# A transformer block on one core: the turn from one batch to the next, rebuilt

## The chip, the cores and the metric

One core of one Trainium2 chip runs the whole program. The metric is device time in microseconds (us) of one execution, lower is better. The core has five engines, each with a queue of its own that runs in order: PE (TensorE: matrix products and transposes), DVE (VectorE), ACT (ScalarE), POOL (GpSimd) and SP (SyncE, which issues every DMA of this kernel). They meet only at semaphores.

## The reference, cut to what matters

A conditioned block for 4 batches of 1,024 tokens and 512 channels, 16 heads of 32 channels, float32:

```
mod = silu(c) @ ada_w.T + ada_b          # shift, scale, gate for attention and for the MLP
h = layernorm(x) * (1 + scale_msa) + shift_msa
x = x + gate_msa * (softmax(mask(q k^T / sqrt(32))) v @ proj_w.T + proj_b)
h = layernorm(x) * (1 + scale_mlp) + shift_mlp
x = x + gate_mlp * (gelu(h @ fc1_w.T + fc1_b) @ fc2_w.T + fc2_b)
```

The gates are rows of 512 channels that differ by batch; the middle x, after attention, is called x1 below.

## The kernel before, in words

The work is cut into 16 steps n = 4b + g: batch b, and group g of four heads (128 channels). A step computes Q and K (line 1121), transposes V (1127), then 32 score tiles by query (1243; DVE takes each row's maximum at 933, ACT the exponentials at 671), then the same 32 tiles by key (1257; ACT at 680). Between the key tiles PE weighs V with the probabilities (`weigh`, 1204) into the PSUM tile `tail`; DVE divides into `attn_ch` (968). The products of a group with `w_proj` (`project`, 1098) are summed into `attn_acc` by DVE (`add_projection`, 838). From n = 4 on, a step also carries a quarter of the MLP of the batch before: `fc1` (1042) ahead of the scores, `fc2` pieces (1075) between them. Four such quarters stand alone after step 15; this is called the tail.

MLP products are made of high and low halves of the operands: DVE or ACT writes the rounded half (`w_hi`, `h2_hi`, `u_hi`), POOL the rest (`w_lo` at 506, `h2_lo` at 521, `u_lo` at 514).

A *turn* is what lies between the last weigh of a batch's last group (steps 3, 7, 11, 15) and the steady run of `fc1` products of its MLP. In it, in this order: the batch's last projection (all 8 token tiles), `fc1_high` (819), `attn_acc * gate1` (786), plus x (791), row statistics (738), normalisation (756), transposes (1031), scale and shift (562, 564), the two halves of h2 (590, 781, 521). Q and K of the next step run on PE beside it; the mask of K (851) and the copy of V (877) stand on DVE behind the second half's statistics.

The order on SP matters too. In the last step of batch b (b >= 1) the finished batch b-1 is gated and added on DVE (786, 791), SP stores it, refills `mlp_acc`, waits for the store, reloads x and `gate1` for the turn (453, 454), and then issues `w_proj` for the step's own projection:

```
                if known(g, G - 1):
                    sp.dma_start(x_next[:, :, :], row_block(x, b)).then_inc(x_again, 16)
                    sp.dma_start(gate1[:, :], gate_dram[bass.ds(b, 1), 0:C].broadcast_to((P, C))).then_inc(x_again, 16)
                if not known(g, 0):
                    sp.wait_ge(proj_full, TT * n)
                    sp.dma_start(w_proj[:, :], at(wproj, g)).then_inc(wproj_loaded, 16)
```

Batches 1 and 2 are two passes of one loop in the program; steps 0 to 3 stand ahead of it and batch 3 behind it.

## Time and profile before

| | us |
|---|---|
| median of 3 runs | 2418.0 |
| the three runs | 2418.0, 2418.69, 2408.97 |
| the profiled execution, device time | 2408.94 |
| its span in the trace | 2407.1 |

The profiled execution is as long as the fastest of the three. Its span and device time differ by 1.8 us. PE is busy for 90% of the span, ACT 58%, PE's weight loads 53%, DVE 52%, POOL 19%; the mean granted TensorE clock is 0.948 of full speed.

### The profile page before, as it was taken

How to read it: one execution, taken by the hardware profiler on the slowest of the kernel's cores; microseconds unless marked ns; L12 is line 12 of the kernel's file. 1: busy time of each engine (PE TensorE's matmuls, PEld its weight loads, DVE VectorE, ACT ScalarE, POOL GpSimd, SP SyncE). 2: the span in 40 equal slices, each digit the busy share in tenths (PEclk: the TensorE clock that was granted, in tenths of full speed). 3: DMA queues.
4: the chain of work that ended last, by engine and by line, in shares of the span. 5: the costliest groups of instructions: out<-in, count | busy, mean ns of one | idle time of the engine just before them, and what ended most of it. 6: DMA issues, size and time to landing. Idle time of an engine off the chain costs nothing.

```text
span 2407.1 us, 25935 instructions
## 1 busy us (share of the span) xinstructions
PE 2161.1 (90%) x8800; PEld 1278.4 (53%) x8800; DVE 1256.8 (52%) x1780; ACT 1404.4 (58%) x1979; POOL 458.1 (19%) x331
## 2 busy tenths in 40 slices
PE   7888888879999999968999999977999999994999
PEld 5433334347374646536556564735646374642777
DVE  4617256487262636747436274737727262556334
ACT  3657585857566574736838384763847566582211
POOL 0000000032121203014040312105121121203542
PEclk9888999989999999989999999988999999896999
DMA  7311202142311204044130303136030211332110
GB/s 245 104 32 41 66 5 68 45 123 53 99 38 32 74 5 131 29 147 127 37 83 24 83 23 85 58 115 157 20 84 19 69 37 35 111 68 69 53 52 35
DMA packets 60114, 167.34 MB, mean 70 GB/s; under 512 B 8424, under 2 KB 10984, under 8 KB 55152
## 3 DMA queue, kind: packets, MB, share of 16 engines
q1 hardware_dynamic: 60016, 166.08, 25.2%
q8 instruction: 56, 0.92, 0.2%
q14 instruction: 42, 0.34, 0.0%
HBM read 99.97 MB, written 14.70 MB: 48 GB/s over the span
## 4 chain that ended last, share of the span: by engine, by line
PE 66%; DVE 13%; ACT 8%; issue 7%; DMA 3%; SPq 1%; POOL 0%; DVEq 0%; ACTq 0%; POOLq 0%
PE tail L1075 12%; PE tail L1042 11%; PE pair L1257 9%; PE tail L1204 9%; PE pair L1121 7%; PE pair L1243 7%; DVE neg_max L933 6%; ACT probs L680 4%; PE pair L1042 4%; PE pair L1098 4%; ACT pair L671 3%; DVE x_next L791 2%; PE tail L1068 2%; DMA w_proj<-in_wproj 2%; DVE attn_acc L786 1%
## 5 line engine op out<-in xcount | busy, mean ns | idle before, releaser
L933 DVE TENSOR_REDUCE neg_max<-pair 128x1 f32<-128x1024 f32 x512 | 608.7, 1218 | 69.2 <-PE pair L1243 58.6
L671 ACT ACTIVATE pair<-pair,neg_max 128x1024 f32<-128x1024 f32 x512 | 557.4, 1089 | 117.1 <-DVE neg_max L933 107.6
L680 ACT ACTIVATE probs<-pair 128x1024 f32<-128x1024 f32 x512 | 493.2, 1022 | 88.8 <-PE pair L1257 44.5
L1243 PE MATMUL pair<-k_st,q_st 97*128 97x512 f32 x1024 | 385.3, 461 | 69.7 <-ACT pair L671 49.3
L506 POOL TENSOR_TENSOR w_lo<-w_raw,w_hi 128x512 fp32r<-128x512 f32 x112 | 147.7, 1351 | 1151.8 <-DVE fc_bias L820 1098.3
L1257 PE MATMUL pair<-q_st,k_st 99*128 99x512 f32 x1024 | 334.9, 448 | 21.7 <-ACT probs L680 16.0
L1257 PEld LDWEIGHTS pair<-q_st,k_st 99*128 99x128 f32 x1024 | 180.2, 200 | 248.3 <-ACT probs L680 168.3
L1243 PEld LDWEIGHTS pair<-k_st,q_st 97*128 97x128 f32 x1024 | 189.9, 196 | 216.0 <-ACT pair L671 137.7
L1204 PE MATMUL tail<-probs,v_tok 128*32 128x512 f32 x2048 | 278.1, 622 | 9.1 <-ACT probs L680 9.1
L1121 PE MATMUL pair<-h,w_qkv 128*128 128x512 f32 x512 | 223.7, 595 | 1.4 <-issue 1.4
L826 DVE CAST u_hi<-u_full 128x512 fp32r<-128x512 f32 x128 | 76.8, 604 | 252.1 <-ACT u_full L599 227.5
L514 POOL TENSOR_TENSOR u_lo<-u_full,u_hi 128x512 fp32r<-128x512 f32 x128 | 167.3, 1311 | 216.3 <-DVE u_hi L826 216.3
L968 DVE TENSOR_TENSOR attn_ch<-tail,den_bc 128x512 f32<-128x512 f32 x32 | 22.1, 692 | 334.5 <-PE tail L1204 334.1
L599 ACT ACTIVATE u_full<-tail,fc_bias 128x512 f32<-128x512 f32 x96 | 66.1, 689 | 220.7 <-PE tail L1042 220.6
L1121 PEld LDWEIGHTS pair<-h,w_qkv 128*128 128x128 f32 x512 | 96.2, 190 | 128.5 <-issue 128.5
L1098 PE MATMUL pair<-w_proj,attn_ch 128*128 128x512 f32 x208 | 104.2, 639 | 38.7 <-DMA w_proj<-in_wproj 36.8
L1068 PE MATMUL tail<-h,w_qkv 128*128 128x512 f32 x256 | 132.7, 603 | 2.6 <-ACT h L562 1.7
L1042 PE MATMUL tail<-h_hi,w_lo 128*128 128x512 f32 x384 | 112.8, 416 | 22.3 <-POOL h_lo L521 22.3
L639 ACT ACTIVATE q_hi<-qf 128x1024 fp32r<-128x1024 f32 x16 | 16.9, 1058 | 180.5 <-DVE qf L851 180.5
L843 DVE TENSOR_TENSOR mlp_acc<-tail,mlp_acc 128x512 f32<-128x512 f32 x128 | 87.6, 684 | 52.0 <-PE tail L1075 51.6
L528 POOL TENSOR_TENSOR q_lo<-qf,q_hi 128x1024 fp32r<-128x1024 f32 x16 | 39.1, 2442 | 375.2 <-ACT q_hi L639 375.2
L1042 PE MATMUL tail<-h_lo,w_hi 128*128 128x512 f32 x384 | 107.1, 401 | 0.0
(119 smaller groups left out, 2532.8 us busy)
## 6 DMA issues: line engine op xcount, KB each, us to landing
w_raw<-in_wfc SPq DMA_DIRECT2D x16, 1026.0 KB, 5.0
x_next<-in_x SPq DMA_DIRECT2D x8, 2048.0 KB, 8.4
q_st<-q_hi SPq DMA_DIRECT2D x128, 128.0 KB, 4.7
k_st<-k_hi SPq DMA_DIRECT2D x128, 128.0 KB, 2.9
w_raw<-in_wfc SPq DMA_DIRECT2D x16, 1024.0 KB, 5.5
w_qkv<-in_wqkv SPq DMA_DIRECT2D x17, 769.5 KB, 4.4
attn_acc<-in_proj_b SPq DMA_DIRECT2D x4, 2048.0 KB, 15.4
mlp_acc<-in_fc_b SPq DMA_DIRECT2D x4, 2048.0 KB, 22.8
```

The costliest lines, as they stand in the source:

```text
L514: nc.gpsimd.tensor_tensor(u_lo[:, j, cols], u_full[:, i % 4, :], u_hi[:, j, cols].bitcast(F32), ALU.subtract).then_inc(u_ready, 1)
L671: nc.scalar.activation(dst[:, :], dst[:, :], ACT.Exp, bias=neg_max[:, t:t + 1], accum_out=den[:, t:t + 1]).then_inc(exp_done, 1)
L680: nc.scalar.activation(probs[:, (kt % 2) * HG + h, :], place(units, "key", j)[:, :], ACT.Exp).then_inc(exp_done, 1)
L933: nc.vector.tensor_reduce(neg_max[:, t:t + 1], place(units, "score", t)[:, :], AX_X, ALU.max, negate=True).then_inc(neg_max_ready, 1)
L1042: last = nc.tensor.matmul(dst, w[:, (k * JT + j) * P:(k * JT + j + 1) * P], h[:, k, half * N:(half + 1) * N], start=a == 0 and k == 0, sto ...
L1068: last = nc.tensor.matmul(tail[:, place * N:(place + 1) * N], w_qkv[:, (2 * KT + k) * P:(2 * KT + k + 1) * P], h1[:, k, half * N:(half + 1 ...
L1075: last = nc.tensor.matmul(tail[:, half * N:(half + 1) * N], u[:, j, tt * P:(tt + 1) * P], w[:, j * C:(j + 1) * C], start=term == 0 and j = ...
L1098: nc.tensor.matmul(full, attn_ch[:, tt * P:(tt + 1) * P], w_proj[:, :], start=True, stop=True).then_inc(proj_full, 1)
L1121: last = nc.tensor.matmul(pair[i][:, half * N:(half + 1) * N], w_qkv[:, (i * KT + k) * P:(i * KT + k + 1) * P], h1[:, k, half * N:(half + ...
L1204: last = nc.tensor.matmul(tail[h * HD:(h + 1) * HD, half * N:(half + 1) * N], v_tok[:, kt, h * HD:(h + 1) * HD], probs[:, (kt % 2) * HG + ...
L1243: last = nc.tensor.matmul(dst[:, half * N:(half + 1) * N], q_st[0:MAX_ROW, h, qt * P:(qt + 1) * P], k_st[0:MAX_ROW, h, half * N:(half + 1) ...
L1257: last = nc.tensor.matmul(dst[:, half * N:(half + 1) * N], k_st[0:MAX_ROW + 2, h, kt * P:(kt + 1) * P], q_st[0:MAX_ROW + 2, h, half * N:(h ...
```

## The change

- **Gate folded.** POOL multiplies `w_proj` by the gate row after each load (`gate_projection`), so that the projection comes out gated.
- **Sums begun from x.** `attn_acc` is loaded with x, and POOL adds the row gate times `proj_b` (`start_sums`; the row is made once, stored to `bias_dram` and broadcast into `row2`). After the last projection `attn_acc` is x1: the gating and the sum with x in the turn are gone, and so are the reload of x and of `gate1` in the last step.
- **Last projection laced.** It moves from the end of the last step into the next one, between Q and K on PE (`last_projection`), with the sums, the statistics and scale and shift on DVE around it (`last_projection_and_norm2`). ACT normalises (`normalize2`), even tiles of h2 are finished by ACT, odd ones by DVE; the first `fc1` product takes its low term of h2 last.
- **Half of Q early.** The first half of the next step's Q is put ahead of the last weigh of every step but the last (`Q_EARLY_AFTER`).
- **Moved to other places.** `w_proj` is loaded in the middle of its step. `fc1_high` and the low half of its weights are made at the end of the step before. The gating of the finished batch moves from DVE to POOL (`finish`); the refill of `mlp_acc` waits until the result is stored. The mask rows on ACT go from the turn to between the GELUs, one head at a time.

The core of the diff:

```diff
-PROJ_PAIR = (0, 1, 2, 1)
+Q_PAIR, K_PAIR, V_PAIR = 2, 0, 1
+Q_EARLY_AFTER = 30
...
-            sp.dma_start(attn_acc[:, :, :], proj_b.broadcast_to((P, TT, C))).then_inc(acc_loaded, 16)
+            sp.dma_start(attn_acc[:, :, :], row_block(x, 0)).then_inc(acc_loaded, 16)
...
+            def load_rows(b):
+
+                sp.dma_start(gate1[:, :], gate_dram[bass.ds(b, 1), 0:C].broadcast_to((P, C))).then_inc(gate1_loaded, 16)
+                sp.dma_start(row2[:, :], bias_dram[bass.ds(b, 1), :].broadcast_to((P, C))).then_inc(bias_loaded, 16)
+
+            def load_wproj(n, g):
+
+                sp.wait_ge(proj_full, TT * n)
+                sp.dma_start(w_proj[:, :], at(wproj, g)).then_inc(wproj_loaded, 16)
...
                 stack_q(n)
                 if ln2 is not None:
-                    sp.wait_ge(x1_ready, 2 * b)
-                    sp.dma_start(row_block(x1_dram, ln2), x_next[:, :, :]).then_inc(x1_stored, 16)
+                    sp.wait_ge(proj_added, TT * G * b)
+                    sp.dma_start(row_block(x1_dram, ln2), attn_acc[:, :, :]).then_inc(x1_stored, 16)
...
                 sp.dma_start(w_qkv[:, :], at(wqkv, g + 1)).then_inc(wqkv_loaded, 16)
                 if ln2 is not None:
-                    sp.wait_ge(h2_ready, TT * b)
-                    sp.dma_start(attn_acc[:, :, :], proj_b.broadcast_to((P, TT, C))).then_inc(acc_loaded, 16)
+
+                    sp.wait_ge(x1_stored, 16 * b)
+                    sp.dma_start(attn_acc[:, :, :], row_block(x, b)).then_inc(acc_loaded, 16)
+                    sp.wait_ge(wproj_gated, G * b)
+                    sp.wait_ge(acc_ready, b)
+                    load_rows(b)
...
                     sp.wait_ge(norm_t[0], TT * ln1 + TT)
                 if fin is not None:
+                    sp.wait_ge(acc_ready, b + 1)
                     sp.dma_start(x_next[:, :, :], row_block(x1_dram, fin)).then_inc(x1_again, 16)
-                    sp.dma_start(gate2[:, :], gate_dram[bass.ds(fin, 1), C:2 * C].broadcast_to((P, C))).then_inc(x1_again, 16)
+                    sp.dma_start(row2[:, :], gate_dram[bass.ds(fin, 1), C:2 * C].broadcast_to((P, C))).then_inc(x1_again, 16)
                 if m is not None:
                     load_next_fc1(m, g)
+                    load_wproj(n, g)
                 if known(n, 0):
...
-                    if not last_batch:
-                        sp.dma_start(x_next[:, :, :], row_block(x, b + 1)).then_inc(x_loaded, 16)
+                if m is None and not known(n, 0):
+                    load_wproj(n, g)
+                if ln2 is not None and not last_batch:
+                    sp.wait_ge(h2_ready, TT * b)
+                    sp.dma_start(x_next[:, :, :], row_block(x, b + 1)).then_inc(x_loaded, 16)
                 if fin is not None:
                     sp.wait_ge(final_ready, b)
...
+                    sp.dma_start(row_block(out, fin), mlp_acc[:, :, :]).then_inc(out_stored, 16)
+                    sp.wait_ge(out_stored, 16 * b)
                     sp.dma_start(mlp_acc[:, :, :], fc2_b.broadcast_to((P, TT, C))).then_inc(mlp_acc_loaded, 16)
-                    sp.wait_ge(out_stored, 16 * b)
-                if known(g, G - 1):
-                    sp.dma_start(x_next[:, :, :], row_block(x, b)).then_inc(x_again, 16)
-                    sp.dma_start(gate1[:, :], gate_dram[bass.ds(b, 1), 0:C].broadcast_to((P, C))).then_inc(x_again, 16)
...
+            def start_sums(b):
+
+                pool.wait_ge(acc_loaded, 16 * (b + 1))
+                pool.wait_ge(bias_loaded, 16 * (b + 1))
+                for t in range(TT):
+                    done = nc.gpsimd.tensor_tensor(attn_acc[:, t, :], attn_acc[:, t, :], row2[:, :], ALU.add)
+                done.then_inc(acc_ready, 1)
+
+            def gate_projection(n, b):
+
+                pool.wait_ge(wproj_loaded, 16 * (n + 1))
+                pool.wait_ge(gate1_loaded, 16 * (b + 1))
+                nc.gpsimd.tensor_tensor(w_proj[:, :], w_proj[:, :], gate1[:, :], ALU.mult).then_inc(wproj_gated, 1)
+
+            def finish(b):
+
+                pool.wait_ge(x1_again, 32 * b)
+                pool.wait_ge(fc2_added, TT * G * b)
+                for t in range(TT):
+                    done = nc.gpsimd.tensor_tensor(mlp_acc[:, t, :], mlp_acc[:, t, :], row2[:, :], ALU.mult)
+                done.then_inc(mlp_gated, 1)
+                pool.wait_ge(mlp_gated, b)
+                for t in range(TT):
+                    done = nc.gpsimd.tensor_tensor(mlp_acc[:, t, :], mlp_acc[:, t, :], x_next[:, t, :], ALU.add)
+                done.then_inc(final_ready, 1)
+
...
-                if m is not None:
-                    split_low(0, m)
                 pool.wait_ge(q_hi_ready, n + 1)
...
+                    start_sums(b)
+                gate_projection(n, b)
+                if fin is not None:
+                    finish(b)
+                if m is not None:
+                    split_low(0, m + 1)
+                elif known(g, G - 1):
+                    split_low(0, 0)
 
             loops(pool, step)
             m = (B - 1) * G
...
+            def normalize2(b, m):
+
+                act.wait_ge(w_ready, 2 * m + 1)
+                for part in range(2):
+                    standard_deviation(1, b, part)
+                    act.wait_ge(norm2_shift, 2 * b + part + 1)
+                    for t in range(TT)[token_tiles(part)]:
+                        nc.scalar.activation(x_next[:, t, :], attn_acc[:, t, :], ACT.Identity, bias=shift[:, t:t + 1],
+                                             scale=rstd[:, t:t + 1]).then_inc(norm_ready[1], 1)
+
...
-                    if ln2 is not None and i == 0:
-                        for t in range(TT // 2, TT, 2):
-                            evacuate(1, ln2, t)
+                    if mask_b is not None:
...
+            def mask_row_of_head(b, i):
...
+                if i < HG:
+                    done = nc.scalar.activation(k_st[MASK_ROW:MASK_ROW + 1, h, :], row, ACT.Copy, scale=NEG, bias=-NEG)
+                else:
+                    done = nc.scalar.activation(q_st[MASK_ROW:MASK_ROW + 1, h, :], row, ACT.Copy)
+                if h == HG - 1:
...
+            def last_projection_and_norm2(n, b):
+
+                add_projection(range(TT // 2), n, b, True)
+                variance2(b, 0)
+                add_projection(range(TT // 2, TT), n, b, True)
+                scale_and_shift2(b, 0)
+                variance2(b, 1)
+                scale_and_shift2(b, 1)
...
-                if m is not None:
-                    fc1_high(m)
-                if ln2 is not None:
-                    dve.wait_ge(x_again, 32 * b)
-                    dve.wait_ge(proj_added, TT * G * b)
...
                 if ln2 is not None:
-                    x1_and_statistics(ln2, 0)
-                    pick_mod(1, ln2)
-                    normalize(1, ln2, attn_acc, 0)
-                    gate_sum(attn_acc, gate1, x1_gated, 1)
-                    x1_and_statistics(ln2, 1)
+                    last_projection_and_norm2(n - 1, ln2)
...
-                if fin is not None:
-
-                    dve.wait_ge(x1_again, 32 * b)
-                    dve.wait_ge(fc2_added, TT * G * b)
-                    gate_sum(mlp_acc, gate2, mlp_gated)
                 dve.wait_ge(den_spread, n + 1)
                 nc.vector.tensor_copy(den_bc[:, :], place(units, "spread", 0)[:, :]).then_inc(den_bc_ready, 1)
-                if fin is not None:
-                    dve.wait_ge(mlp_gated, b)
-                    add_residual(mlp_acc, None, 0)
-                    add_residual(mlp_acc, final_ready, 1)
+                if m is not None:
+                    fc1_high(m + 1)
+                elif known(g, G - 1):
+                    fc1_high(0)
...
-                if known(g, G - 1):
-                    for j in range(TT // 2):
-                        add_projection((2 * j, 2 * j + 1), n, b, pair[PROJ_PAIR[j]])
...
-                for a, (w, h) in enumerate(((w_lo, h2_hi), (w_hi, h2_lo), (w_hi, h2_hi))):
+                for a, (w, h) in enumerate(((w_lo, h2_hi), (w_hi, h2_hi), (w_hi, h2_lo))):
+                    if a == 2 and h2_lo_at is not None:
+                        pe.wait_ge(h2_ready, h2_lo_at)
...
+            def last_projection(n):
+
+                pe.wait_ge(wproj_gated, n + 1)
+                for tt in range(TT):
+                    if tt >= 6:
+                        pe.wait_ge(proj_added, TT * n + tt - 5)
+                    project(n, (tt,), at_boundary=True)
...
+                if known(n, 0):
+                    pe.wait_ge(wq_scaled, 2)
+                    query_or_key(Q_PAIR, 0)
+                query_or_key(Q_PAIR, 1)
+                if ln2 is not None:
+                    last_projection(n - 1)
+                    pe.wait_ge(proj_added, TT * (n - 1) + 4)
+                for half in range(HALVES):
+                    query_or_key(K_PAIR, half)
...
                 if ln2 is not None:
-                    pe.wait_ge(attn_ready, HALVES * n)
                     pe.wait_ge(q_full_ready, HALVES * (n + 1))
                     for t in range(TT // 2):
                         transpose_tile(1, ln2, t)
-                    pe.wait_ge(h2_ready, TT * ln2 + TT // 2)
+                    pe.wait_ge(k_full_ready, HALVES * (n + 1))
+                    pe.wait_ge(v_ready, n + 1)
+                    for t in range(TT // 2, TT):
+                        transpose_tile(1, ln2, t)
+                    for odd in range(2):
+                        pe.wait_ge(h2_split[odd], TT // 2 * ln2 + TT // 4)
                 if m is not None:
                     pe.wait_ge(w_ready, 2 * m + 1)
                     pe.wait_ge(attn_ready, HALVES * n)
-                    fc1(m, 0)
+                    fc1(m, 0, h2_lo_at=TT * ln2 + TT // 2 if ln2 is not None else None)
...
+                if more:
+                    pe.wait_ge(wq_scaled, 2 * n + 4)
+                    pe.wait_ge(exp_done, 2 * TILES * n + TILES + Q_EARLY_AFTER)
+                    query_or_key(Q_PAIR, 0)
                 for half in range(HALVES):
                     weigh(TT - 1, half)
```

## Rows read from the trace of the kernel before

**Rows 1.** The page, chain that ended last: shares of the span by engine.

```profile
PE 66%; DVE 13%; ACT 8%; issue 7%; DMA 3%; SPq 1%; POOL 0%; DVEq 0%; ACTq 0%; POOLq 0%
```

**Rows 2.** The chain in order of time, merged: start us, us, what.

```profile
488.45 7.12 PE pair L1098 x16
...
930.58 2.80 PE tail L1042 x12
...
1028.73 7.63 SPq L454
1036.48 13.09 DMA w_proj<-in_wproj
1049.69 8.78 PE pair L1098 x16
```

**Rows 3.** Windows: stretch, its us, busy us per engine, granted clock, DMA share.

```profile
488.30:533.10 44.80, 32.52 (x103) 18.70 (x100) 41.24 (x65) 20.43 (x33) 17.49 (x10) 0.85 0.45 123
1037.10:1099.60 62.50, 34.51 (x103) 19.29 (x101) 41.35 (x64) 22.39 (x33) 17.50 (x10) 0.75 0.45 139
1605.30:1664.40 59.10, 34.55 (x101) 20.43 (x102) 42.02 (x67) 21.49 (x35) 17.68 (x11) 0.80 0.52 151
2164.20:2218.80 54.60, 17.41 (x53) 11.02 (x50) 34.77 (x62) 11.16 (x29) 14.77 (x9) 0.64 0.28 82
```

**Rows 4.** What PE waited for: us in total, times, longest us.

```profile
PE pair L1098 <- DMA w_proj<-in_wproj: 36.8, 3, 12.7
```

**Rows 5.** Timeline of PE, last weigh of step 5 and the Q and K behind it.

```profile
766.57 1.92 PE L1204 MATMUL tail<-probs,v_tok 128*32 128x512 f32 x16 [0.57 <-ACT probs L680]
768.42 14.00 PE L1121 MATMUL pair<-h,w_qkv 128*128 128x512 f32 x32
```

**Rows 6.** Groups of DVE by form: busy us, mean ns, idle before.

```profile
L838 DVE TENSOR_TENSOR attn_acc<-pair,attn_acc 128x512 f32<-128x512 f32 x104 | 71.0, 690 | 66.2 <-PE pair L1098 65.7
L738 DVE BATCH_NORM_STATS2 bn<-x_next 128x6 f32<-128x512 f32 x64 | 39.1, 680 | 4.5 <-DMA x_next<-in_x 4.3
L851 DVE SCALAR_TENSOR_TENSOR kf<-pair,w_qkv,mask_u 128x512 f32<-128x512 f32 x32 | 23.7, 750 | 55.0 <-PE pair L1121 54.7
L877 DVE COPY v_tok<-pair 128x1024 f32<-128x1024 f32 x16 | 19.6, 1222 | 1.6
L786 DVE TENSOR_TENSOR mlp_acc<-mlp_acc,gate 128x512 f32<-128x512 f32 x24 | 14.7, 676 | 0.0
L564 DVE TENSOR_SCALAR attn_acc<-pair,mod 128x128 f32<-128x128 f32 x32 | 10.9, 403 | 0.0
L747 DVE BATCH_NORM_AGGREGATE mean_var<-bn 128x2 f32<-128x6 f32 x64 | 5.5, 153 | 0.1
```

**Rows 7.** Groups of ACT by form, same columns.

```profile
L590 ACT ACTIVATE h_hi<-attn_acc 128x512 fp32r<-128x512 f32 x16 | 10.1, 630 | 0.5
```

**Rows 8.** Timeline of ACT in the first turn: an h2 tile to the next.

```profile
517.01 1.49 ACT L562 ACTIVATE attn_acc<-tail,mod 128x128 f32<-128x128 f32 x4
519.07 1.49 ACT L562 ACTIVATE attn_acc<-pair,mod 128x128 f32<-128x128 f32 x4
```

**Rows 9.** Groups of POOL by form, same columns.

```profile
L514 POOL TENSOR_TENSOR u_lo<-u_full,u_hi 128x512 fp32r<-128x512 f32 x128 | 167.3, 1311 | 216.3 <-DVE u_hi L826 216.3
L521 POOL TENSOR_TENSOR h_lo<-attn_acc,h_hi 128x512 fp32r<-128x512 f32 x32 | 43.8, 1374 | 59.8 <-ACT h_hi L590 40.9 <-DVE h_hi L781 18.9
```

**Rows 10.** The chain after step 7, where DVE starts the next step.

```profile
1058.65 3.87 issue
```

**Rows 11.** Timeline of DVE, the last MLP sum of step 7.

```profile
997.85 0.69 DVE L843 TENSOR_TENSOR mlp_acc<-tail,mlp_acc 128x512 f32<-128x512 f32 x1
```

**Rows 12.** DMA issues: KB each, median us to landing.

```profile
mlp_acc<-in_fc_b SPq DMA_DIRECT2D x4, 2048.0 KB, 22.8
out_x<-x_next SPq DMA_DIRECT2D x3, 2048.0 KB, 8.5
```

**Rows 13.** SP's own waits: us in total, times, longest us.

```profile
SPq L438 <- DVE max_rows L920: 571.6, 31, 36.4
```

More of the change, by code:

```diff
@@ L472, in _ @@
                 sp.wait_ge(final_ready, B - 1 + end)
-                sp.dma_start(row_block(out, B - 1)[:, first:end, :], x_next[:, first:end, :]).then_inc(out_stored, 16)
+                sp.dma_start(row_block(out, B - 1)[:, first:end, :], mlp_acc[:, first:end, :]).then_inc(out_stored, 16)
             sp.wait_ge(wqkv_loaded, 16 * (B * G + 1))
@@ L732, in pick_mod, with statistics @@
                 vecs = slice(2 * KT * which, 2 * KT * (which + 1))
+                if part is not None:
+                    vecs = slice((2 * which + part) * KT, (2 * which + part + 1) * KT)
                 nc.vector.tensor_copy(mod[:, vecs], mod_all[:, bass.ds(b, 1), vecs].rearrange("p o f -> p (o f)")).then_inc(mod_ready[which], 1)
-            def statistics(which, part=None):
+            def statistics():
+                for t in range(TT):
+                    last = nc.vector.bn_stats(bn6[:, t, :], x_next[:, t, :])
+                last.then_inc(norm_step, 1)
@@ new lines, in normalize1 @@
+            def normalize1(b):
+                for t in range(TT):
+                    last = nc.vector.bn_aggr(mean_var[:, t, :], bn6[:, t, :])
+                last.then_inc(var_ready[0], 1)
+                dve.wait_ge(std_ready[0], b + 1)
+                nc.vector.reciprocal(rstd[:, :], std[:, :]).then_inc(norm_step, 1)
+                dve.wait_ge(norm_step, 3 * b + 2)
+                nc.vector.scalar_tensor_tensor(out=shift[:, :], in0=mean_var[:, :, 0], scalar=-1.0, in1=rstd[:, :],
+                                               op0=ALU.mult, op1=ALU.mult).then_inc(norm_step, 1)
+                dve.wait_ge(norm_step, 3 * b + 3)
+                for t in range(TT):
+                    nc.vector.tensor_scalar(x_next[:, t, :], x_next[:, t, :], rstd[:, t:t + 1], shift[:, t:t + 1],
+                                            ALU.mult, ALU.add).then_inc(norm_ready[0], 1)
@@ L1032, in transpose_tile, with fc1 @@
                 last.then_inc(norm_t[which], 1)
-            def fc1(m, i, out=tail):
+            def fc1(m, i, out=tail, h2_lo_at=None):
                 j, half = i % JT, i // JT
@@ L1092, in fc2_alone, with project, query_or_key @@
                     fc2_term(tt, 2, u_lo, w2_hi, tt % 2)
-            def project(n, tiles, dst):
+            def project(n, tiles, at_boundary=False, beside_scores=False):
                 for tt in tiles:
                     pe.wait_ge(attn_ready, HALVES * n + tt // (TT // HALVES) + 1)
-                    full = tail[:, 0:N] if dst is None else dst[:, (tt % 2) * N:(tt % 2 + 1) * N]
+                    full = tail[:, 0:N] if beside_scores else proj_place(tt, at_boundary)
                     nc.tensor.matmul(full, attn_ch[:, tt * P:(tt + 1) * P],
                                      w_proj[:, :], start=True, stop=True).then_inc(proj_full, 1)
+            def query_or_key(place, half):
+                i = (Q_PAIR, K_PAIR).index(place)
+                for k in range(KT):
+                    last = nc.tensor.matmul(pair[place][:, half * N:(half + 1) * N], w_qkv[:, (i * KT + k) * P:(i * KT + k + 1) * P],
+                                            h1[:, k, half * N:(half + 1) * N], start=k == 0, stop=k == KT - 1)
+                last.then_inc(qkv_full, 1)
+            def last_projection(n):
[4 more added lines that the diff above has]
+                    project(n, (tt,), at_boundary=True)
             modulate_chunk(0)
```

256 lines of the change are left out of this document (110 added, 146 removed).

## The prediction

> **What bounds the kernel now.** I read the page first, then the chain of waits in order of time, and then cut the span at the ends of the last weighs. The chain is two thirds PE [rows 1], so inside a step little is to be had without less work on PE. The exceptions are the four turns. Measured from the end of the last weigh to where the `fc1` products run steadily, they take 44.8, 62.5, 59.1 and 54.6 us, and PE's granted clock falls to 0.64 to 0.85 in them [rows 3]. In the first turn PE goes from the weigh straight into the projection, 7.1 us. In the three later ones `w_proj` is not there: SP is still issuing the reload of `gate1` behind x, so the load starts late and lands 13.1 us later [rows 2]; PE waits 36.8 us for it in three waits [rows 4], and the cold projection takes 8.8 us [rows 2]. The rest of a turn is a chain of DVE and ACT operations, with Q, K and V beside it.
>
> **What goes.** First the wait for `w_proj`: it is loaded in the middle of the step, and nothing queued before it on SP depends on this step's end. SP now waits at the load for projections that were done before the scores. What stands behind it is the issue of the score maxima, and SP's slack there is 571.6 us in 31 waits, 18 us each [rows 13]. Second, the gate products and sums with x leave the turn. Third, `fc1_high` goes to the key tiles, where DVE waits.
>
> **The new turn.** I add it up from W, the end of the last weigh. Half of Q has been done. The other half costs 14.0 / 4 = 3.5 us [rows 5]. Projection tiles follow at 7.12 / 8 = 0.89 us [rows 2], so four are full at 7.1; the last of their sums (0.69 [rows 6]) ends at 7.8. DVE then does four statistics (4 x 0.68) and aggregates (4 x 0.15) [rows 6], to 11.1, adds the other four tiles (2.8), to 13.9, and makes scale and shift, to 14.3 with 0.4 as my estimate for the two tiny operations; ACT's square root falls beside the sums. The new normalisation on ACT has no row. The nearest is the 128x512 copy from SBUF, 0.63 us [rows 7]; the bounds I take are 0.5 (a tile of evacuation, 1.49 us, is three of them [rows 8]) and 0.7. ACT does the first four to 16.8. DVE's second half of statistics runs to 17.6, root, scale and shift to 18.3, ACT's last four to 20.8. Even tiles of h2 then come from ACT every 2.06 us [rows 8], at 22.9 and 24.9. Meanwhile PE has finished the projections at 10.6 and K at 17.6, which K's mask does not wait for; DVE masks K (1.5) and copies V (1.2) [rows 6], to 21.0, and its odd tiles (4 x 0.40 [rows 6] plus a copy of up to 0.63) end at 23.2 and 25.4. `fc1` starts its first product there and needs the low halves for its last third: POOL makes four at 1.37 us [rows 9] from 22.9 on, to 28.4. With a third of 2.80 us [rows 2] and 1.5 us for a PE that has idled (half of such a product again, at the lower clock level), the second `fc1` product starts at W + 30.8. The first one is done in it, as in the old turns of rows 3 but the last.
>
> W itself comes later. PE idles only 0.57 us before the last weigh [rows 5]; the early half of Q puts 3.5 us there, so W moves by 2.9 and the work behind it shrinks by 3.5. A turn thus ends 33.7 us after the old W, say 34. In an ordinary step, where Q and K run on PE right behind the weigh, the whole gain is 0.57 us; there are twelve such boundaries: 6.8 us.
>
> In the loop over the batches DVE stood 3.9 us at the turn after step 7 with nothing to wait for that the profile shows [rows 10]. The same jump back is in the new kernel, and now there is less waiting to hide it in, since the second half of Q takes only 3.5: I charge 3 us to that turn (bounds 0 and 3.9 from the row; it could also be more if transfers crowd it). The Trainium skill (Runtime: NRT & Kernel Launch, Instruction fetch mechanics) says that a taken branch out of the two pages held forces a fetch before the engine goes on. By that rule the 3 us stay; if the pause came from something the change removes, the total would be 3 us lower.
>
> The tail has no Q, K or V: four tiles summed at 4.3, statistics to 7.6, sums to 10.4, scale and shift 10.8, second half 14.8, ACT's last normalisation 17.3, first even tile 19.4, four low halves from there to 24.9, and 1 us for the clock: 26.
>
> | place | before | after | gain |
> |---|---|---|---|
> | turn after step 3 | 44.8 | 34 | 10.8 |
> | after step 7 | 62.5 | 37 | 25.5 |
> | after step 11 | 59.1 | 34 | 25.1 |
> | tail | 54.6 | 26 | 28.6 |
> | 12 boundaries | | | 6.8 |
>
> That is 96.8 us. The profiled execution took 2408.9 us of device time, so 2312. Two of the three runs were 9 us longer than it; the forecast is for executions like the profiled one, and the range covers the others.
>
> **What is costed at nothing, and its cover.** `finish` on POOL: the last MLP sum of step 7 is in at 998.5 [rows 11]. Sixteen operations at 1.31 us [rows 9] end at 1019.5, the low half of the `fc1` weights at 1025. ACT's normalisation waits for that, and needs it at W + 11 = 1051: 26 us of cover. If it were gone, each late microsecond would lengthen a turn by one. `start_sums` (8 operations, 10.5 us) lies in the score stage, where POOL is idle and DVE reads PSUM. The gating of `w_proj` is one operation, behind a load whose condition is met before the scores. K's low half comes at W + 31 (twice the columns of rows 9 behind the four at 28.4), its stacks behind it; `u_hi` waits for the stacks, and four buffers let four `fc1` products, 11 us, go on without it, to W + 42: at most 2 us. The mask rows (1,024 elements each, at most twice the 0.63 of 512 columns [rows 7]) fit between GELUs that follow `fc1` products 2.8 us apart [rows 2]. x loaded in place of the bias is as many bytes. The small loads and the product at the start are under 0.5 us.
>
> **Rivals.** *Late stacks* (0.13). The result is stored from 1019.5 on at the earliest, the store takes 8.5, and the refill of `mlp_acc` is now issued after it; before, the refill landed 22.8 us after its issue, beside the store [rows 12]. Taking 15 for it alone, it ends at about 1043, 3 us behind the new W of 1040, with weights, Q's stacks, the 2 MB store of x1 and K's stacks to follow in one queue. If K's stacks come 10 to 15 us late, `u_hi` and with it `fc1` stop, in three turns: 2340 to 2357. For it: the DMA share is already 0.45 to 0.52 in the turns [rows 3]. Against: K's stacks are not wanted before W + 42. POOL takes 1.94 times what DVE took for the same product (1.31 [rows 9] against 0.68 [rows 6]), and a slower `finish` is what would start this. The Trainium skill (GPSIMD Engine Reference, Elementwise — side-by-side cycle accounting) keeps "use DVE for elementwise" as its rule; by it the move is a loss wherever POOL is waited for.
>
> *More than I count* (0.10). Without the clock charges and the 3.9 us pause, with ACT at 0.5, and with the slower clock behind the late turns gone too: 2270 to 2292.
>
> *The stall only moves* (0.04). If the gated `w_proj` came as late as the ungated one did, 37 us return in three turns and PE cools again; with late stacks on top the total is within 0.5% of before. It needs POOL to reach the gating over 25 us late, and its queue before it is only `u_lo` and one split.
>
> *Slower* (0.05). SP now does three more things between the MLP weights and the maxima in a turn's step, and one in every other. If SP reached the issue of the maxima late, the key tiles would wait in all 16 steps. The point from which it decides is the 18 us of slack [rows 13] plus the gain, 97 / 16 = 6 a step: 24 us more blocking on SP in each step make the kernel slower, for instance 30 us give 2312 + 16 x 12 = 2504. The load of `w_proj` is 256 KB and its condition is met long before, so I see 3 to 8.
>
> **How the numbers follow.** My forecast, 2292 to 2335 around 2312, has 0.68. The range 2285 to 2348 leaves out about half of the late stacks, of the larger gain, and both cases above. A difference of 0.5%, 12 us, is about what a measurement of this kernel can tell from none (the three runs spread by 9.7): faster 0.91, same 0.04, slower 0.05.
>
> **What would show it.** Right: no wait of PE for the load of `w_proj`, or for its gating; about 31 us from W to the second `fc1` product at the first and third turn, 26 in the tail; POOL's second low split ended before W; a Q product ahead of the last weigh, and ordinary steps shorter by half a microsecond only. Wrong: ACT waiting for POOL before the normalisation; `u_hi` waiting for stacks beyond the sixth `fc1` product; SP reaching the maxima late; statistics or ACT's normalisation above 0.75 us each, which would be contention that I left out. The forecast fails most easily in the turn's sum, since each of its 30 us is a chain over four engines.

## The result, and the profile after

The changed kernel takes 2330.2 us (median of 4 runs, 2326.2 to 2332.0) against 2417.1 for the kernel before (2409.0 to 2418.7). The ratio is 0.9655, 95% interval 0.9636 to 0.9674. The profiled execution took 2326.2 (span 2324.4). Against the profiled one of before that is 82.7 us less, where 96.8 were forecast; by the medians it is 86.9. The median lies 18 us above the forecast of 2312, and 5 us below the upper end of its range.

The page after: busy time of PE, and the shares of the chain that ended last [rows 1].

```profile
PE 2158.1 (93%) x8800; PEld 1270.9 (55%) x8800; DVE 1177.0 (51%) x1673; ACT 1419.8 (61%) x1997; POOL 569.1 (24%) x427
PE 69%; issue 11%; DVE 9%; ACT 8%; POOL 3%; DMA 1%; SPq 0%; ACTq 0%; DVEq 0%; POOLq 0%
```

DMA went from 3% to 1% of the chain: the waits of `project` for `w_proj` [rows 4] have no row any more. "Issue" rose from 7% to 11%, but that is no pause of PE: the chain now runs along POOL in the first two turns, and four stretches of it (24.5, 14.4, 29.5 and 14.4 us) are time in which POOL stands idle between its operations there.

What PE waited for in the changed kernel (us in total, times, longest us), the rows that matter here:

```profile
PE pair L1166 <- issue: 8.1, 1, 8.1
PE tail L1103 <- ACT h_hi L656: 7.6, 3, 2.6
PE pair L1103 <- POOL h_lo L546: 6.7, 1, 6.7
PE pair L1319 <- ACT q_st L681: 3.9, 2, 1.9
```

In these rows the engine, tile and line that waited stand first, behind the arrow what ended the wait. The second and third row are the turns themselves, as the prediction adds them up. The first and the last are not in its sum at that size: 8.1 us of PE at its Q product after step 7 with nothing shown to wait for ("issue"), and the first score (L1319) that waits for a mask row written on ACT (L681).

The four turns after, from the end of the last weigh to the second `fc1` product (in the tail the first). The columns are those of rows 3:

```profile
488.59:518.22 29.63, 26.45 (x92) 14.95 (x93) 25.74 (x56) 18.04 (x34) 9.63 (x6) 0.94 0.49 134
1028.70:1067.87 39.17, 28.25 (x94) 15.75 (x93) 25.55 (x56) 17.78 (x33) 9.35 (x6) 0.87 0.53 140
1580.12:1608.56 28.44, 24.89 (x92) 14.16 (x93) 24.83 (x56) 17.17 (x33) 8.79 (x6) 1.00 0.63 183
2110.38:2134.37 23.99, 13.12 (x49) 7.55 (x49) 19.81 (x51) 14.96 (x30) 5.26 (x5) 0.89 0.42 107
```

They were 44.8, 62.5, 59.1 and 54.6 us [rows 3]. The forecast had 30.8, 33.8, 30.8 and 26. Three came out 1.2 to 2.4 us shorter, the one after step 7 5.4 longer. The timeline of PE shows where in it (start us, us, line, idle before):

```profile
1026.78 1.92 PE L1280 MATMUL tail<-probs,v_tok 128*32 128x512 f32 x16
1036.78 5.37 PE L1166 MATMUL pair<-h,w_qkv 128*128 128x512 f32 x8 [8.08 <-issue]
1041.99 3.60 PE L1159 MATMUL pair<-w_proj,attn_ch 128*128 128x512 f32 x8
```

Between the last weigh and the second half of Q the engine waits 8.1 us for nothing that the profile shows, and that half then takes 5.4 instead of the 3.7 us of other turns.

Where the 82.7 us came from. Both traces are cut at the ends of the stretches of rows 3 and of the four rows above (second `fc1` product of steps 4, 8 and 12, first one of the tail), and between them where PE begins to transpose V in steps 5, 7, 9, 11, 13 and 15. So a "turn" row holds the step before its turn too, and a row "behind the turns" ends with Q and K of the next step:

| stretch | forecast gain | measured |
|---|---|---|
| steps 0 to 3 and their turn | 12.5 | 14.9 |
| turn after step 7 | 25.5 | 21.7 |
| turn after step 11 | 25.1 | 26.2 |
| tail's turn | 28.6 | 30.5 |
| steps 4, 8, 12, behind the turns | 1.7 | -11.8 |
| the other steps | 3.4 | 2.9 |
| rest of the tail | 0 | -1.7 |

Two stretches hold the whole shortfall of 14.1 us, and more: the steps right behind the turns (13.5 us) and the turn after step 7 (3.8). The others gave 3.2 us more than forecast. The experiments take up both, then the question of how much the early load alone is worth, and then the cover of `finish`.

### The profile page after: what moved, and what is told of

The parts are those of the page before. It is cut to its first block, busy times and chain, and to the rows that moved or that the text cites. A ratio compares the mean times of both kernels' runs of the same rounds, so it can differ in the third digit from the quotient of the medians.

```text
span 2324.4 us, 25988 instructions
## 1 busy us (share of the span) xinstructions
PE 2158.1 (93%) x8800; PEld 1270.9 (55%) x8800; DVE 1177.0 (51%) x1673; ACT 1419.8 (61%) x1997; POOL 569.1 (24%) x427
## 4 chain that ended last, share of the span: by engine, by line
PE 69%; issue 11%; DVE 9%; ACT 8%; POOL 3%; DMA 1%; SPq 0%; ACTq 0%; DVEq 0%; POOLq 0%
PE tail L1136 12%; PE tail L1103 11%; PE tail L1280 10%; PE pair L1333 10%; PE pair L1166 8%; PE pair L1319 7%; DVE neg_max L1008 6%; PE pair L1103 4%; ACT probs L756 3%; ACT pair L747 3%; PE pair L1159 3%; PE tail L1129 2%; DVE attn_acc L924 1%; PE tail L1077 1%; POOL h_lo L546 1%
## 5 line engine op out<-in xcount | busy, mean ns | idle before, releaser
L1319 PE MATMUL pair<-k_st,q_st 97*128 97x512 f32 x1024 | 388.4, 464 | 73.4 <-ACT pair L747 47.4
L1333 PE MATMUL pair<-q_st,k_st 99*128 99x512 f32 x1024 | 338.1, 452 | 20.1 <-ACT probs L756 14.3
L1319 PEld LDWEIGHTS pair<-k_st,q_st 97*128 97x128 f32 x1024 | 190.2, 196 | 222.5 <-ACT pair L747 133.4
L531 POOL TENSOR_TENSOR w_lo<-w_raw,w_hi 128x512 fp32r<-128x512 f32 x112 | 140.0, 1282 | 480.3 <-DVE fc_bias L906 418.5
L1166 PE MATMUL pair<-h,w_qkv 128*128 128x512 f32 x512 | 230.1, 602 | 8.1 <-issue 8.1
L714 ACT ACTIVATE q_hi<-qf 128x1024 fp32r<-128x1024 f32 x16 | 16.9, 1057 | 158.1 <-DVE qf L937 158.1
L1103 PE MATMUL tail<-h_hi,w_hi 128*128 128x512 f32 x384 | 107.1, 401 | 0.0
## 6 DMA issues: line engine op xcount, KB each, us to landing
mlp_acc<-in_fc_b SPq DMA_DIRECT2D x4, 2048.0 KB, 16.9
```

The source lines that it names most:

```text
L531: done = nc.gpsimd.tensor_tensor(lo[:, cols], w_raw[:, cols], hi[:, cols].bitcast(F32), ALU.subtract)
L1103: last = nc.tensor.matmul(dst, w[:, (k * JT + j) * P:(k * JT + j + 1) * P], h[:, k, half * N:(half + 1) * N], start=a == 0 and k == 0, sto ...
L1166: last = nc.tensor.matmul(pair[place][:, half * N:(half + 1) * N], w_qkv[:, (i * KT + k) * P:(i * KT + k + 1) * P], h1[:, k, half * N:(hal ...
L1319: last = nc.tensor.matmul(dst[:, half * N:(half + 1) * N], q_st[0:MAX_ROW, h, qt * P:(qt + 1) * P], k_st[0:MAX_ROW, h, half * N:(half + 1) ...
L1333: last = nc.tensor.matmul(dst[:, half * N:(half + 1) * N], k_st[0:MAX_ROW + 2, h, kt * P:(kt + 1) * P], q_st[0:MAX_ROW + 2, h, half * N:(h ...
```

## The experiments

The kernel before, run again beside them, had medians of 2414.4 to 2415.5 us (2417.1 beside the changed kernel). So a difference of two medians from different sets of runs is good to some 3 us.

### Mask rows ahead of the GELUs

```diff
             def gelus(m, src, ln1=None, mask_b=None):
                 for i in range(JT * HALVES):
                     j = i % JT
+                    if mask_b is not None and i:
+                        for row in ((0, 1) if i == 1 else (i,)):
+                            mask_row_of_head(mask_b, row)
                     act.wait_ge(fc1_full, JT * HALVES * m + i + 1)
...
-                    if mask_b is not None:
-                        mask_row_of_head(mask_b, i)
```

> The changed kernel with each mask row of ACT put ahead of a GELU (rows 0 and 1 ahead of the second) in place of behind it; nothing else. Theory: the steps behind the three turns lost 5 to 6 us each because the last mask row, behind the last GELU, holds PE's first score product for 1.9 to 2.0 us, and the granted clock falls after that gap. Then the gap goes in three places: 6 us less, and up to 16 if the clock stays up too: 2314 to 2325. Rival: the clock falls there in any case, from the idle time of the turn itself: 2 us a turn at most, 2324 or more, and the clock in the first 9 us of the scores stays near 0.8 in two of the three.

In the changed kernel, the end of the first turn on ACT and on PE. A mask row stands behind each GELU, and the last one behind the last:

```profile
539.45 0.69 ACT L665 ACTIVATE u_full<-tail,fc_bias 128x512 f32<-128x512 f32 x1 [1.03 <-PE tail L1103]
540.16 1.05 ACT L681 ACTIVATE q_st<-mask_u 1x1024 fp32r<-1x1024 uint8 x1
```

```profile
541.35 0.79 PE L1319 MATMUL pair<-k_st,q_st 97*128 97x512 f32 x2 [1.93 <-ACT q_st L681]
541.94 1.91 PE L1129 MATMUL tail<-h,w_qkv 128*128 128x512 f32 x2
542.86 1.84 PE L1319 MATMUL pair<-k_st,q_st 97*128 97x512 f32 x2
```

PE stands still for 1.9 us, and the score and V products right after take 1.9 us where their successors take 1.0. The windows of that stretch, first of the changed kernel, then of this one (granted clock is the third number from the end):

```profile
537.00:545.00 8.00, 6.07 (x18) 3.74 (x17) 2.35 (x4) 5.71 (x7) 2.57 (x2) 0.80 0.00 0
```

```profile
537.00:545.00 8.00, 8.00 (x28) 4.84 (x26) 5.52 (x7) 6.62 (x8) 2.57 (x2) 1.00 0.00 1
```

Measured: 2310.1 us (2309.0 to 2310.9), ratio 0.9578 [0.9552, 0.9604]: 20 us under the changed kernel, and 4 under the least that was expected. The wait for the mask row is gone, the clock stays at 1.00 (2.4 GHz) where it had fallen in part to the lower level (1.2 GHz), and by the traces 14.1 of the 16.3 us between the two profiled spans are gained behind the turns, in steps 4, 8 and 12 (6.2, 2.9, 5.0, by the cuts of the table). That is all of what those steps had lost. The pauses themselves add up to 5.8 us (1.9, 1.9 and, in step 12, one of 2.0 shown as "issue"). In steps 4 and 12 the clock falls to 0.80 over the 8 us from the pause on; in step 8 it stays at 1.00, and that is the step that lost least.

By the start of the key tiles 9.6 of the 14.1 us are gained. The other 4.5 us come later, in the key tiles, and there the clock differs again. The same 10 us of step 4, where the key tiles begin, in the changed kernel, in this one, and in the one below that puts the later refill on top of it:

```profile
590.00:600.00 10.00, 8.52 (x25) 3.81 (x24) 2.30 (x8) 8.27 (x10) 0.00 (x0) 0.66 0.20 61
590.00:600.00 10.00, 9.08 (x50) 3.03 (x48) 0.68 (x3) 7.99 (x9) 0.00 (x0) 1.00 0.64 213
590.00:600.00 10.00, 8.51 (x25) 3.81 (x24) 2.67 (x11) 8.76 (x10) 0.00 (x0) 0.67 0.13 26
```

In the third the mask rows stand ahead as well and the refill has not moved yet, PE does not pause at the first score, and the clock still falls here. So this later part is not shown to come from the mask rows. What the pauses don't account for goes with the clock, though no run here holds the clock fixed to show it alone.

### Q not ahead of the last weigh

```diff
-                if known(n, 0):
-                    pe.wait_ge(wq_scaled, 2)
-                    query_or_key(Q_PAIR, 0)
+                pe.wait_ge(wq_scaled, 2 * n + 2)
+                query_or_key(Q_PAIR, 0)
...
-                if more:
-                    pe.wait_ge(wq_scaled, 2 * n + 4)
-                    pe.wait_ge(exp_done, 2 * TILES * n + TILES + Q_EARLY_AFTER)
-                    query_or_key(Q_PAIR, 0)
```

> The changed kernel with both halves of Q behind the last weigh again; nothing else. Theory: the early half fills only the 0.57 us that PE idled before the last weigh, so each of 15 boundaries loses 0.6: plus 9 us, 2339. Rival: the early half is what shortens the turn (Q's mask and the projection start 3.5 us earlier): then the three turns lose 3 us each more, plus 18 us, 2348. Second rival: it moves the last weigh and the sums of the turn back for nothing: no change or 5 us less.

Measured: 2338.4 us (2330.8 to 2340.0), ratio 0.9686 [0.9655, 0.9717], 8.2 more than the changed kernel, as the first theory had it (2339). Its waits of PE:

```profile
PE pair L1166 <- issue: 10.0, 1, 10.0
PE tail L1279 <- ACT probs L756: 9.1, 16, 0.6
```

The 0.57 us before each last weigh [rows 5] is back, sixteen times. The early half of Q is worth these 8 to 9 us, and the pause after step 7 is there without it too.

### The loop written out, and the refill later

Two ways to the same pause. The first takes the jump away:

```diff
-            with eng.Fori(1, B - 1) as b:
+            for b in range(1, B - 1):
```

> The changed kernel with the loop over batches 1 and 2 written out, so that no engine jumps back after step 7; nothing else. Theory: PE's 8.1 us and DVE's 7.1 us with no wait shown behind the last weigh of step 7 are the jump back: they go, and the turn after step 7 becomes as long as the one after step 11: 8 to 11 us less, 2320. Rival: they come from the transfers alone (DMA share 0.92 to 0.94 until the very end of the pause), which slow straight code as well: the pause stays or moves, within 3 us of 2330.

The second leaves the jump, and issues the 2 MB refill of `mlp_acc` only behind the next step's Q and the first half of K:

```diff
                     sp.wait_ge(out_stored, 16 * b)
+                    if not last_batch:
+                        sp.wait_ge(qkv_full, 2 * HALVES * (n + 1) + HALVES)
                     sp.dma_start(mlp_acc[:, :, :], fc2_b.broadcast_to((P, TT, C))).then_inc(mlp_acc_loaded, 16)
```

> The changed kernel with the refill of the MLP sums issued only when Q of the next step is complete, in the last steps of batches 1 and 2; the jump back stays. Theory: the pause after step 7 is the jump back's fetch held up by that refill; without it the pause is 1 to 4 us, as the 3.9 us of the kernel before: 4 to 7 us less, 2324. Rival: the length of the pause has nothing to do with the transfers: unchanged. If the refill then delays the stacks behind it, up to 5 us of it are given back in each of two turns, and PE is seen waiting in the MLP products.

The timeline of PE with the loop written out:

```profile
1028.39 1.92 PE L1280 MATMUL tail<-probs,v_tok 128*32 128x512 f32 x16
1030.25 3.70 PE L1166 MATMUL pair<-h,w_qkv 128*128 128x512 f32 x8
```

And with the refill later:

```profile
1034.11 1.92 PE L1282 MATMUL tail<-probs,v_tok 128*32 128x512 f32 x16
1037.92 3.67 PE L1168 MATMUL pair<-h,w_qkv 128*128 128x512 f32 x8 [1.88 <-issue]
```

Measured: 2317.7 us written out (2313.3 to 2321.4), ratio 0.9604 [0.9576, 0.9632]; 2320.4 with the refill later (2318.9 to 2324.8), ratio 0.9619 [0.9593, 0.9646], the latter some 4 us less than its theory had. So the pause belongs to the jump: it is 8.1 us with the refill under way (10.0 without the early Q, 6.5 with the mask rows ahead), 1.9 without it, and nothing without the jump. In the changed kernel SP issued these (start us):

```profile
1009.51 0.42 SPq L481 DMA_DIRECT2D out_x<-mlp_acc  x1
1016.73 0.40 SPq L483 DMA_DIRECT2D mlp_acc<-in_fc_b  x1
1017.66 0.35 SPq L413 DMA_DIRECT2D w_raw<-in_wfc  x1
1044.06 5.02 SPq L388 DMA_DIRECT2D q_st<-q_hi  x8
```

The refill takes 16.9 us by the median of the DMA table, so it lands near 1033.6 by that estimate, and PE goes on at 1036.8. The 1 MB load of `w_raw` stands right behind it, and the edit delays both, so no run tells which of the two holds the jump up. Together they keep the DMA engines busy to the end of the pause: their share is 1.00 from 1030 to 1034, 0.26 to 1037 and 0.03 from there to 1040.

### The kernel before with the early load alone

```diff
                 if m is not None:
                     load_next_fc1(m, g)
+                    if not known(g, 0):
+                        sp.wait_ge(proj_full, TT * n)
+                        sp.dma_start(w_proj[:, :], at(wproj, g)).then_inc(wproj_loaded, 16)
...
                 if known(g, G - 1):
                     sp.dma_start(x_next[:, :, :], row_block(x, b)).then_inc(x_again, 16)
                     sp.dma_start(gate1[:, :], gate_dram[bass.ds(b, 1), 0:C].broadcast_to((P, C))).then_inc(x_again, 16)
-                if not known(g, 0):
-                    sp.wait_ge(proj_full, TT * n)
-                    sp.dma_start(w_proj[:, :], at(wproj, g)).then_inc(wproj_loaded, 16)
```

(In steps 1 to 3, which have no MLP, the load stands behind that of `den_row`.)

> The kernel before with one edit: the load of w_proj is issued in the middle of its step, nothing else. My theory: this alone takes away PE's 36.8 us of waiting for that load in three turns, and since PE then goes into the projection without a pause, about 2 us of its cold 8.8 us each as well, 6 in all: about 43 us, so 2370 to 2380, a ratio near 0.982. The rest of the 83 us that the change gained then belongs to the lacing, the folded gate and the normalisation on ACT. Rival: the wait only moves to the DVE chain behind the projection (gate, sum with x, statistics, which had waited for the same DMAs of x and gate1): then under 15 us are gained, above 2400. Second rival: the load was all of it, and the time comes to 2340 or less.

Measured: 2366.8 us (2360.4 to 2369.7), ratio 0.9809 [0.9778, 0.9839]: 48.7 us less than the kernel before in the same set of runs, and 3 us below what was expected. Of the 86.9 us between the medians of the kernel before and the changed one (2417.1 - 2330.2), this one moved line gives over half. The last three of its turns:

```profile
1036.07:1085.55 49.48, 32.56 (x102) 17.57 (x101) 38.71 (x64) 22.39 (x33) 18.62 (x10) 0.86 0.61 170
1589.04:1633.68 44.64, 32.16 (x102) 18.64 (x101) 40.27 (x64) 19.32 (x30) 17.41 (x10) 0.81 0.59 185
2131.70:2170.63 38.93, 13.81 (x48) 9.30 (x49) 32.28 (x60) 10.53 (x27) 11.75 (x8) 0.65 0.31 107
```

They gain 13.0, 14.5 and 15.7 us on rows 3, where each had waited 12.3 for `w_proj` on the average [rows 4], and the second is now as long as the turn after step 3 had always been (44.8 [rows 3]). The first still holds a pause of 3.9 us in front of its Q product, shown as "issue". The wait did not move. What the rest of the change does is the step from 45 to 29 us in a turn: DVE is busy 39 and 40 us in the first two of these and 25 to 26 us in the new turns. How that step divides between the lacing, the folded gate and the normalisation on ACT, no run shows.

### A longer finish on POOL

```diff
                 done.then_inc(mlp_gated, 1)
-                pool.wait_ge(mlp_gated, b)
+                for k, op in enumerate((ALU.add, ALU.subtract)):
+                    pool.wait_ge(mlp_gated, 3 * b - 2 + k)
+                    for t in range(TT):
+                        done = nc.gpsimd.tensor_tensor(mlp_acc[:, t, :], mlp_acc[:, t, :], row2[:, :], op)
+                    done.then_inc(mlp_gated, 1)
+                pool.wait_ge(mlp_gated, 3 * b)
...
-                dve.wait_ge(mlp_gated, B + tt)
+                dve.wait_ge(mlp_gated, 3 * (B - 1) + 1 + tt)
```

> The changed kernel with finish on POOL made about 21 us longer: it also adds row2 to the finished sums and takes it away again, 16 more operations of 1.3 us. My forecast costed finish at nothing, with 26 us of cover, and about 27 us were there: then ACT's normalisation does not wait for POOL, and the time stays within 5 us of the changed kernel's 2330. The result's store and the refill of mlp_acc move 21 us back. In the kernel with the later refill that cost fc1 one wait of 1.8 us in a turn, so up to 4 us more here. Rival (late stacks): the stacks of K come 10 to 15 us late in two turns: 2350 or more.

In the changed kernel POOL did this after step 7:

```profile
988.58 10.10 POOL L568 TENSOR_TENSOR mlp_acc<-mlp_acc,row 128x512 f32<-128x512 f32 x8 [31.12 <-DVE mlp_acc L929]
998.76 10.72 POOL L572 TENSOR_TENSOR mlp_acc<-mlp_acc,x_next 128x512 f32<-128x512 f32 x8
1009.59 5.01 POOL L531 TENSOR_TENSOR w_lo<-w_raw,w_hi 128x512 fp32r<-128x512 f32 x4
```

Measured: 2342.1 us (2334.9 to 2350.0), ratio 0.9702 [0.9666, 0.9738], 12 us more, which neither side had: under the rival's 2350, over the 5 us and the 4 more of mine. POOL's own cover held: ACT waits for POOL before a normalisation only in the tail, 0.8 us. What gave way was the queue of DMAs. SP's issues after step 7 in this kernel:

```profile
1031.49 0.42 SPq L481 DMA_DIRECT2D out_x<-mlp_acc  x1
1039.94 0.40 SPq L483 DMA_DIRECT2D mlp_acc<-in_fc_b  x1
1040.88 0.35 SPq L413 DMA_DIRECT2D w_raw<-in_wfc  x1
1041.34 12.09 SPq L388 DMA_DIRECT2D q_st<-q_hi  x8
```

The eight Q stacks took 12.1 us to issue instead of 5.0, and K's behind them came late for the `fc1` products. Behind the turns after steps 7 and 11 DVE's `u_hi` waited for K's stacks, and then PE for the GELU. The wait of DVE after step 7, in the changed kernel and in this one:

```profile
DVE u_hi L912 <- DMA k_st<-k_lo: 8.0, 1, 8.0
DVE u_hi L917 <- DMA k_st<-k_lo: 16.3, 1, 16.3
```

The waits of PE, all of this kernel:

```profile
PE tail L1108 <- ACT u_full L670: 12.3, 2, 6.4
PE pair L1108 <- ACT u_full L670: 4.5, 1, 4.5
```

The first row is the two turns, 6.4 and 5.9 us: the late stacks of the prediction exist. The second is in the tail, which has no stacks. There ACT stood still for 7.2 us ahead of rounding the weights of `fc2`, whose load (`w_raw`) SP had issued behind the store and the refill:

```profile
ACT q_st L693 <- DMA w_raw<-in_wfc: 7.2, 1, 7.2
```

Against the 16.8 us of these three waits stands the pause of the jump, which shrank to 1.7 us with the refill out of its way.

### Put together

With the mask rows ahead, the refill later, and in the tail the low term of h2 last in the first `fc1` product:

```diff
-            pe.wait_ge(h2_ready, TT * (B - 1) + TT // 2)
-            fc1_alone(m, range(JT))
+            for odd in range(2):
+                pe.wait_ge(h2_split[odd], TT // 2 * (B - 1) + TT // 4)
+            fc1(m, 0, pair[2], h2_lo_at=TT * (B - 1) + TT // 2)
+            fc1_alone(m, range(1, JT))
```

> The changed kernel with three edits together: mask rows ahead of the GELUs, the refill of mlp_acc behind the next step's Q and K, and in the tail the first fc1 product takes its low term of h2 last. Each by what was measured: masks 2330 to 2310, refill 10 less in a kernel with the pause, tail up to 3. If they add up: 2296 to 2302, a ratio of 0.951 to 0.954. Rival: with the masks ahead the pause was 6.5 us and the refill only wins back the part above 2, and it crowds the stacks: 2304 to 2310.

With the mask rows ahead, the loop written out, and the same edit of the tail:

> The changed kernel with the mask rows ahead of the GELUs, the loop over the batches written out, and the same edit of the tail. By what was measured singly: masks 20, no jump back 12.5, tail up to 3: 2295 to 2300. Rival: the two gains overlap, since both ease the turn after step 7: 2302 to 2308.

Measured: 2311.7 us with the refill (2309.4 to 2317.0), ratio 0.9579 [0.9546, 0.9611], no better than the mask rows alone, and above both the theory and its rival; 2296.8 us written out (2296.1 to 2298.2), ratio 0.9514 [0.9485, 0.9542], the best kernel of this study, 33 us below the changed one, as the theory had it. There the gains nearly add up: 20.1 and 12.5 singly and some 3 for the tail's edit, 33.4 together. In the other the refill's gain is lost again: by the traces the turn after step 7 gains 8.2 us on the kernel with the mask rows alone, and steps 8 and 12 behind the turns lose 8.0. DVE's wait after step 7 in it, then PE's, then a window of step 12:

```profile
DVE u_hi L915 <- DMA k_st<-k_lo: 11.7, 1, 11.7
```

```profile
PE tail L1106 <- ACT u_full L670: 3.6, 2, 1.9
```

```profile
1610.00:1620.00 10.00, 8.23 (x29) 6.25 (x28) 7.43 (x7) 5.23 (x6) 8.52 (x7) 0.83 0.92 331
```

K's stacks are late by enough to stop PE for 1.9 and 1.8 us (behind the turns after steps 7 and 11), and the clock falls once more (0.83; with the mask rows alone it is 1.00 there); step 12 alone is 6 us longer. The edit of the tail brought some 3 us: PE's wait there is 3.5 us for the high halves, where it was 6.7 for the low ones.

## Why the prediction was right, and where it was off

**The wait for `w_proj`** went as argued, and so did what it is worth: no row of it is left, and the load moved by itself gives 48.7 us, a little more than its 36.8 us of wait and the cold projections (43 by the expectation).

**The turn's sum** held within 2.4 us where neither jump nor mask row is in it. Step by step in the turn after step 11, with W at 1580.1 (first ACT, then DVE):

```profile
1593.46 2.93 ACT L648 ACTIVATE x_next<-attn_acc,shift,rstd 128x512 f32<-128x512 f32 x4 [1.01 <-DVE shift L855]
1597.07 2.93 ACT L648 ACTIVATE x_next<-attn_acc,shift,rstd 128x512 f32<-128x512 f32 x4 [0.45 <-DVE shift L855]
```

```profile
1587.83 2.46 DVE L840 BATCH_NORM_STATS2 bn<-attn_acc 128x6 f32<-128x512 f32 x4
1593.34 2.47 DVE L840 BATCH_NORM_STATS2 bn<-attn_acc 128x6 f32<-128x512 f32 x4
```

Four tiles are summed at W + 7.8, as forecast. Four statistics take 2.5 instead of 2.7. ACT's normalisation, which had no row, is 0.73 us a tile, above my bound of 0.7, and ends at W + 19.9 (20.8 forecast). `fc1` then has no charge for a PE that has idled: the granted clock is 1.00 in that turn, so the 1.5 us charged for it were not spent. In the best kernel, where neither jump nor late mask row is left, the three turns take 28.4, 28.5 and 28.9 us: the sum of 30.8 was some 2 us too long in each. That this part erred on the long side is luck, and it hid a part of what the jump and the mask rows cost.

**The boundaries** of ordinary steps gained 0.4 to 0.5 us each by the traces where nothing else changed (steps 5 and 6), against 0.57 forecast.

**The jump back** was in the sum, mis-sized: 3 us charged, 8.1 measured, and 1.7 more in a Q product at the lower clock. I had written that transfers could make it more, and left it out of the bounds. The runs show that they do: the refill, which the change moved behind the store, and the load of `w_raw` behind it are under way when the jump comes. The Trainium skill (Runtime: NRT & Kernel Launch, Instruction fetch mechanics) says that a taken branch out of the pages held waits for a fetch by DMA. The traces agree as far as they go: no pause without the jump, 1.7 to 1.9 us with the transfers away, 8.1 us with a refill under way.

**The mask rows** are the term that failed. They were costed at nothing because they "fit between GELUs". They do: a row of 1.06 us fits in the 2.8 us. But the last one stands behind the last GELU, where nothing follows that could hide it, and the first score waits for it. That is 1.9 to 2.0 us of PE behind each of three turns. With the rows ahead of the GELUs 14 us are gained there by the traces, the clock's share included (4.5 of them in the key tiles, where the cause is open), and 20 us by the medians. That is as much as the whole gap between 96.8 and 82.7; the 3.8 us that the jump's turn lost were nearly made good by the other stretches.

**`finish` on POOL** cost nothing, as forecast: it took 20.9 us (21 reckoned), and the low split behind it ended at 1014.6, long before ACT's first normalisation at 1052.1. The Trainium skill (GPSIMD Engine Reference, Elementwise — side-by-side cycle accounting) advises DVE for elementwise work. POOL's products take 1.26 us here and its sums 1.34, by the rows shown, against DVE's 0.68 for a product [rows 6], twice as long (the 1.31 that the prediction took is a difference, not a product). But in no turn of the changed kernel does ACT's normalisation wait for them. The work was hidden.

**Late stacks** did not happen, but the cover was of another kind than I named. I asked whether POOL ends in time. What ends first is the room in the queue: `u_hi` waits 8.0 us for K's stacks in the changed kernel without harm to PE, 11.7 with the refill in the turn (PE 1.9), 16.3 with the longer finish (PE 6.4). The harm begins at about 10 us: from 16.3 - 6.4 and 11.7 - 1.9, and likewise (9.9 to 10.3) from three of the four other such waits in these kernels. The last, after step 11 with the later refill alone, was 12.2 us and cost PE 0.2, in a turn where PE's clock was lower (0.80 and 0.86 where the changed kernel has 1.00). That is close to the 11 us of four buffers in the prediction. So 2 us were left, not 26. In the best kernel, with no pause at the jump, that wait is 9.5 us, still without harm.

**The other rivals.** Of "more than I count" only the shorter turns showed. The stall did not move. SP had room: no wait of PE or ACT in the changed kernel is put down to the stacks of the maxima.

What stays open: the clock in the first 490 us. The changed kernel and its variants but the one without the early Q do the same work there, yet the last weigh of step 3 starts between 486.7 and 492.4 us, and from 50 to 100 us the granted clock is 0.83 in the fastest and 0.76 in the slowest. A single profile of one of these kernels is uncertain by these 6 us; the comparisons above rest on medians, or on stretches cut at the same points. Such a stretch is uncertain too where the clock falls in one kernel and not in another that does the same work, as at the key tiles of step 4: some 2 us there.

## What to carry to other kernels

A small operation that "fits between" others fits only as long as something follows that hides it: look at the last one of the row, and at who waits for it; a PE that stands still for 2 us there can pay for it again in the clock, as in two of three places here. When an edit moves a bulk transfer, look up what else uses the DMA engines at that time without a row of its own: a jump back in the program, and small transfers that are queued behind it. And split a large change by moving one line of it alone in the old kernel; over half of this one's gain was a load issued earlier.

## What the runs showed of the hardware

A pause of an engine at a taken jump depends on the traffic: 6.5 to 10.0 us while a 2 MB load and the 1 MB load behind it ran (8.1 in the changed kernel), 1.7 to 1.9 us with both moved back. The 3.9 us of the kernel before [rows 10] are taken for the same pause; no run wrote out the loop of that kernel. Eight 128 KB stacks took SP 12.1 us to issue right behind a 2 MB load, and 5.0 us in the changed kernel, where that load was issued 27 us earlier. An ACT copy on one partition of 1,024 elements takes 1.05 us, as long as `q_hi`'s of 1,024 elements on 128 partitions (1.06; the one reads uint8, the other float32). And a wait of PE of 1.9 us can be followed by products at nearly half speed (1.84 us against 1.04 for the same two score products), with a granted clock of 0.80 over the 8 us around them; after an equal wait in step 8 it stayed at 1.00.
